# Inverse products on whole sums for every half, and twelve halves' normed rows transposed by DMA

## The diff under test

Every half now multiplies the whole fp32 sums in `acc` with one fp32 `inv_sb`. The step `psplit`, the tiles `acc_hi`, `acc_lo`, `y_low` and `inv_parts`, and one of the 18 staged float loads are gone; the reader of the sums is one VectorE product in place of three operations. For halves 1 to 12 (`BY_DMA`) the step `x2t` is gone: in beat 10, behind the norm, ScalarE and VectorE write the fp16 parts of the rows as they stand into a tile `parts`, and SyncE issues four transposing DMAs for the half, each of 128 rows by 512 fp16 elements, into `x2T_hi` and `x2T_lo`. Each of the four PSUM banks in the ring has a semaphore of its own for its readers.

```diff
-NFLOAT, NCODE, CODE_SLOTS = 18, 35, 5
+NFLOAT, NCODE, CODE_SLOTS, TEMPS = 17, 35, 5, 4
+BY_DMA = range(1, HALVES - 3)
...
-    if beat == 0 and 0 <= n - 3 < HALVES:
+    if beat == 0 and 0 <= n - 3 < HALVES and n - 3 not in BY_DMA:
         steps += [("x2t", n - 3, 0), ("x2t", n - 3, 1)]
...
-    if beat in SPLIT_OF_BEAT and convs and n - 1 not in LIGHT:
-        steps += [("psplit", n - 1, SPLIT_OF_BEAT[beat])]
+    if beat == 10 and n - 2 in BY_DMA:
+        steps += [("x2part", n - 2, 0), ("x2part", n - 2, 1), ("x2dma", n - 2)]
...
+                elif kind == "x2dma":
+                    m, = at
+                    if m == BY_DMA[0]:
+                        sp.wait_ge(code_done, NCODE)
+                        for n in range(CODE_SLOTS):
+                            sp.wait_ge(wd_saved[n], 16 * saves_before[n][NCODE])
+                    if m >= 2:
+                        sp.wait_ge(gate_up_ready, HB * (m - 1))
+                    for part, dst, done in ((0, x2T_hi, x2_hi_done), (1, x2T_lo, x2_lo_done)):
+                        for b in range(2):
+                            sp.wait_ge(done, 2 * (m if part == 0 else by_dma(m)) + b + 1)
+                            sp.dma_start_transpose(dst[:, :, rows(pair_block(m, b))], parts[:, b, part, :]).then_inc(x2t_in, 16)
...
-                elif kind == "psplit":
-                    n, i = at
-                    act.wait_ge(temp_added, temp["mul", n, i, i, 1] + 1)
...
-                    A(acc_hi[:, i % 2, :, :], acc[:, i, :, :], ACT.Copy).then_inc(acc_hi_done, 1)
...
+                elif kind == "x2part":
+                    m, b = at
+                    act.wait_ge(ln_done[LN1], 2 * m + b + 1)
+                    if m > BY_DMA[0]:
+                        act.wait_ge(x2t_in, 64 * by_dma(m))
+                    A(parts[:, b, 0, :], row_tile(m, b), ACT.Copy).then_inc(x2_hi_done, 1)
...
-                elif kind == "psplit":
-                    n, i = at
-                    pool.wait_ge(acc_hi_done, splits[kind, n, i] + 1)
-                    G.tensor_tensor(acc_lo[:, i % 2, :, :], acc[:, i, :, :], f32(acc_hi[:, i % 2, :, :]), ALU.subtract)\
-                     .then_inc(acc_lo_done, 1)
...
-                        if n - 1 in WHOLE:
+                        if n:
                             dve.wait_ge(bank_ready, use["iv", n - 1, i] + 1)
-                        elif n:
-                            dve.wait_ge(acc_lo_done, splits["psplit", n - 1, i] + 1)
...
-                    TT(y_low[:, :, :], sums[:, :, 1, :], y, ALU.mult).then_inc(y_step, 1)
-                    dve.wait_ge(y_step, 2 * number + 1)
-                    TT(y, sums[:, :, 0, :], y, ALU.mult).then_inc(bank_read, 1)
-                    dve.wait_ge(bank_read, k + 1)
-                    TT(y, y, y_low[:, :, :], ALU.add).then_inc(y_step, 1)
+                    sums = bank_of(k)[:, :W].rearrange("p (c t) -> p c t", c=2)
+                    TT(y, sums, y, ALU.mult).then_inc(bank_read[bank_index[k]], 1)
...
+                elif kind == "x2part":
+                    m, b = at
+                    dve.wait_ge(x2_hi_done, 2 * m + b + 1)
+                    TT(parts[:, b, 1, :], row_tile(m, b), parts[:, b, 0, :], ALU.subtract).then_inc(x2_lo_done, 1)
...
                     for c in range(2):
-                        both, high = dst[:, c * W:(c + 1) * W], dst[:, c * W:c * W + P]
...
                         for r in range(2):
-                            mm(both, acc_hi[:, i % 2, r, rows(c)], flat(inv_parts[:, r, :, :]), start=r == 0, stop=False)
-                            last = mm(high, acc_lo[:, i % 2, r, rows(c)], inv_parts[:, r, 0, :], start=False, stop=r == 1)
+                            last = mm(dst[:, rows(c)], acc[:, i, r, rows(c)], inv_sb[:, r, :], start=r == 0, stop=r == 1)
...
-                    if q == 0:
-                        pe.wait_ge(bank_read, use["x2t", m, 1] + 1)
+                    if q == 0 and m in BY_DMA:
+                        pe.wait_ge(x2t_in, 64 * by_dma(m + 1))
+                    elif q == 0:
+                        pe.wait_ge(*read_of(use["x2t", m, 1]))
```

More of the change, by code:

```diff
@@ L127, in beat_steps @@
     products = [(n - 1, j, i) for j, i in PAIRS_OF_BEAT[beat]] if convs else []
-    if beat in EARLY_SPLIT_OF_BEAT and convs and n - 1 in LIGHT and n - 1 not in WHOLE:
-        steps += [("psplit", n - 1, EARLY_SPLIT_OF_BEAT[beat])]
     if u:
@@ L177, in beat_steps @@
     return steps
-STAGE_OF_BEAT = {0: (2, 3), 1: (4, 5, 6), 2: (7, 8), 3: (9, 10), 4: (11, 12), 5: (13, 14), 6: (15, ), 7: (16, ), 8: (17, )}
+STAGE_OF_BEAT = {0: (2, 3), 1: (4, 5, 6), 2: (7, 8), 3: (9, 10), 4: (11, 12), 5: (13, 14), 6: (15, ), 7: (16, )}
 SPEC_OF_BEAT = {(0, 6): 0, (0, 7): 1, (0, 8): 2, (1, 0): 3}
@@ L203, in program @@
             now = beat_steps(n, beat)
-            at = next((k for k, s in enumerate(now) if s[0] in ("psplit", "mul")), len(now)) if n in (1, 2) else len(now)
+            at = next((k for k, s in enumerate(now) if s[0] == "mul"), len(now)) if n in (1, 2) else len(now)
             steps += now[:at] + setup_steps(n, beat) + now[at:]
@@ L227, in build @@
         convs = count(steps, "conv")
-        splits = count(steps, "psplit")
         made = count(steps, "mul", "ln2")
-        two_sums = count([s for s in steps if s[0] == "y" and s[1] not in LIGHT], "y")
         temp = {s: k for k, s in enumerate(s for s in steps if s[0] == "ln2" or s[0] == "mul" and (s[2] or s[4]))}
@@ L238, in build @@
         fwd_hi, fwd_lo = (sb(f"fwd_{n}", [P, 2 * P], F32R) for n in ("hi", "lo"))
-        inv_parts = sb("inv_parts", [P, 2, 2, P], F32R)
+        inv_sb = sb("inv_sb", [P, 2, P], F32)
         filt = sb("filt", [P, TB, 2, D], F32)
@@ L257, in build @@
         acc = sb("acc", [P, TB, 2, W], F32)
-        acc_hi, acc_lo = (sb(f"acc_{n}", [P, 2, 2, W], F32R) for n in ("hi", "lo"))
-        tmp = sb("tmp", [P, 4, 2, W], F32)
+        tmp = sb("tmp", [P, TEMPS, 2, W], F32)
         za_hi, za_lo = (sb(f"za_{n}", [P, 2, L], F32R) for n in ("hi", "lo"))
@@ L264, in build @@
         hid = sb("hid", [P, 2, W], F32)
-        y_low = sb("y_low", [P, 2, P], F32)
+        parts = sb("parts", [P, 2, 2, D], F16)
         hid_hi, hid_lo = (sb(f"hid_{n}", [P, 2, W], F32R) for n in ("hi", "lo"))
@@ L295, in build @@
         gate_up_ready, down_done = sem("gate_up_ready"), sem("down_done")
-        bank_read, made_done = sem("bank_read"), sem("made_done")
+        bank_read, made_done = [sem(f"bank_read{n}") for n in range(4)], sem("made_done")
         temp_added = sem("temp_added")
@@ L302, in build @@
         tap2_done, tap1_done, v1_done = sem("tap2_done"), sem("tap1_done"), sem("v1_done")
-        v_hi_done, acc_hi_done, acc_lo_done = sem("v_hi_done"), sem("acc_hi_done"), sem("acc_lo_done")
-        y_step, z_hi_done, z_lo_done = sem("y_step"), sem("z_hi_done"), sem("z_lo_done")
-        res_biased, x2_hi_done = sem("res_biased"), sem("x2_hi_done")
+        v_hi_done, z_hi_done, z_lo_done = sem("v_hi_done"), sem("z_hi_done"), sem("z_lo_done")
+        res_biased, x2_hi_done, x2_lo_done = sem("res_biased"), sem("x2_hi_done"), sem("x2_lo_done")
+        x2t_in = sem("x2t_in")
         half_down, tail_added, tail_normed = sem("half_down"), sem("tail_added"), sem("tail_normed")
@@ L330, in build @@
                 floats.append((fwd, fwd_hi[:, :], fwd_lo[:, :]))
-        floats.append((inv.rearrange("p (r t) -> p r t", r=2), inv_parts[:, :, 0, :], inv_parts[:, :, 1, :]))
         for kb in range(CB):
@@ L356, in build @@
         gate_codes = {0: down_code[0], 4: down_code[4], 8: down_code[8]}
-        inv_whole = y_low[:, :, :]
         small_w = flat(hid[:ORDER, :, :])[:, :3 * ORDER].rearrange("p (a b) -> p a b", a=3)
@@ L367, in build, with last_use, read_of @@
         wide_ring = [bank[0][:, :], bank[1][:, :], flat(gate_up[0][:, :, :]), flat(gate_up[1][:, :, :])]
-        wide_uses = use["x2t", 0, 0] // 4 * 4
+        wide_uses = use["x2t", 0, 0]
+        bank_index = [k % 4 if k < wide_uses else (k - wide_uses) % 2 for k in range(len(use))]
         def bank_of(k):
-            return wide_ring[k % 4] if k < wide_uses else bank[k % 2][:, :]
+            return wide_ring[bank_index[k]]
+        def last_use(index, k):
+            return max((n for n in range(k) if bank_index[n] == index), default=None)
+        def read_of(k):
+            return bank_read[bank_index[k]], bank_index[:k + 1].count(bank_index[k])
         def row_tile(m, b):
@@ L377, in temp_of @@
         def temp_of(step):
-            return tmp[:, temp[step] % 4, :, :]
+            return tmp[:, temp[step] % TEMPS, :, :]
         def z_of(n, i):
@@ L383, in z_of, with by_dma @@
             return zb_hi[:, i % 2, :, :], zb_lo[:, i % 2, :, :]
+        def by_dma(m):
+            return min(max(m - BY_DMA[0], 0), len(BY_DMA))
         def pair_block(m, b):
@@ L443, in _ @@
                 load_float(k)
-            sp.dma_start(inv_whole, inv.rearrange("p (r t) -> p r t", r=2)).then_inc(inv_in, 16)
```

(69 more changed lines are left out.)

## The program it belongs to

```
x0, x1, v = split(conv3(x @ in_proj_w.T + in_proj_b), 3)   # causal, per channel
k = filter_k(...)                                          # MLP of positions, times a decay
v = fftconv(v * x1, k, filter_bias)                        # convolution along the sequence
x = layernorm(x + (v * x0) @ out_proj_w.T + out_proj_b)
gate, up = silu(qlinear(x, wg)), qlinear(x, wu)            # weights are (code - 128) * scale
x = layernorm(x + qlinear(gate * up, wd))
```

## Where the time went without the edit

| what | value |
|---|---|
| profiled execution, its own time | 1063.65 us |
| its span in the profile | 1061.5 us |
| TensorE busy | 1023.4 us (96%) |
| VectorE busy | 781.3 us (74%) |
| GpSimd busy | 639.2 us (60%) |
| ScalarE busy | 461.2 us (43%) |
| TensorE share of the chain that ended last | 81% |
| granted TensorE clock, mean | 0.987 of full speed |
| DMA queue of the kernel's transfers, share of 16 engines' span | 27.2% |
| load of a block of `wd`, 256 KB, issue to landing, median | 2.6 us |

### Its profile

How to read it: one execution, slowest core, us unless ns; L and a number is a source line. 1 busy time by engine, 2 the same in 40 slices (tenths; PEclk the granted TensorE clock), 3 DMA queues, 4 the chain that set the end, 5 groups by cost and what they waited for, 6 DMA issues and landing times.

```text
span 1061.5 us, 18026 instructions
## 1 busy us (share of the span) xinstructions
PE 1023.4 (96%) x6394; PEld 831.9 (78%) x6394; DVE 781.3 (74%) x1416; ACT 461.2 (43%) x986; POOL 639.2 (60%) x685
## 2 busy tenths in 40 slices
PE   7998799999999999999999999999999999989996
PEld 5577678888888888888888888888888888868774
DVE  6577776877788787777878777787877778775554
ACT  4565344434454443444444444544435444424242
POOL 4578765675757567475756747575674756585210
PEclk9898899999999999999999999999999999999998
DMA  7565202222221312321122222312121212222232
GB/s 233 179 189 186 73 22 70 90 80 61 80 90 41 100 41 80 95 85 50 52 93 76 80 61 80 90 47 93 41 82 59 80 52 64 75 60 81 91 103 75
DMA packets 51783, 89.66 MB, mean 84 GB/s; under 512 B 6314, under 2 KB 11178, under 8 KB 51694
## 3 DMA queue, kind: packets, MB, share of 16 engines
q1 hardware_dynamic: 50930, 88.25, 27.2%
q10 hardware_dynamic: 764, 0.27, 0.1%
HBM read 77.22 MB, written 11.27 MB: 83 GB/s over the span
## 4 chain that ended last, share of the span: by engine, by line
PE 81%; DVE 7%; issue 4%; ACT 3%; POOL 2%; DMA 1%; ACTq 0%; SPq 0%; POOLq 0%; DVEq 0%
PE gate_up L995 12%; PE gate_up L996 12%; PE bank L852 10%; PE bank L854 10%; PE bank L853 10%; PE down L1006 7%; PE down L1007 7%; PE bank L956 3%; PE bank L978 1%; PE spectrum L852 1%; PE spectrum L854 1%; PE spectrum L853 1%; DVE tmp L755 1%; PE bank L909 1%; PE bank L957 1%
## 5 line engine op out<-in xcount | busy, mean ns | idle before, releaser
L602 ACT ACTIVATE hid<-gate_up,gate_scale 128x256 f32<-128x256 f32 x176 | 83.2, 473 | 208.3 <-PE gate_up L996 204.1
L755 DVE TENSOR_TENSOR tmp<-spectrum,filt 128x512 f32<-128x512 f32 x256 | 172.7, 679 | 0.0
L637 POOL TENSOR_TENSOR acc<-acc,tmp 128x256 f32<-128x256 f32 x160 | 124.4, 778 | 78.4 <-DVE tmp L755 68.1
L995 PE MATMUL gate_up<-x2T_hi,wg_sb 128*128 128x256 f16 x704 | 165.1, 275 | 0.0
L996 PE MATMUL gate_up<-x2T_lo,wu_sb 128*128 128x256 f16 x704 | 163.3, 273 | 0.0
L996 PE MATMUL gate_up<-x2T_lo,wg_sb 128*128 128x256 f16 x704 | 163.3, 273 | 0.0
L995 PE MATMUL gate_up<-x2T_hi,wu_sb 128*128 128x256 f16 x704 | 163.2, 273 | 0.0
L852 PE MATMUL bank<-xT_hi,win_hi 128*128 128x512 f32 x360 | 150.2, 417 | 2.9 <-POOL win_lo L620 1.7
L1006 PE MATMUL down<-wd_sb,hid_hi 128*128 128x512 f32 x352 | 147.8, 420 | 4.3 <-DVE hid_lo L842 2.2
L854 PE MATMUL bank<-xT_hi,win_lo 128*128 128x512 f32 x360 | 144.0, 400 | 0.0
L853 PE MATMUL bank<-xT_lo,win_hi 128*128 128x512 f32 x360 | 144.0, 400 | 0.0
(11 more groups left out here) (170 smaller groups left out, 2177.7 us busy)
## 6 DMA issues: line engine op xcount, KB each, us to landing
wd_sb<-wd_scratch SPq DMA_DIRECT2D x176, 256.0 KB, 2.6
xstage<-in_x SPq DMA_DIRECT2D x32, 256.0 KB, 4.3
x<-in_x SPq DMA_DIRECT2D x28, 256.0 KB, 2.7
out<-x SPq DMA_DIRECT2D x28, 256.0 KB, 3.3
x<-in_win SPq DMA_DIRECT2D x12, 256.0 KB, 4.8
acc<-in_decay SPq DMA_DIRECT2D x4, 256.0 KB
x<-in_wout SPq DMA_DIRECT2D x4, 256.0 KB, 2.8
x2T_hi<-in_wu SPq DMA_DIRECT2D x4, 256.0 KB, 4.1
```

The source lines that it names most:

```text
L637: G.tensor_tensor(acc[:, i, 0, :], acc[:, i, 0, :], t[:, 1, :], ALU.subtract)
L755: TT(dst, spectrum[j % 2][:, :, :], k_part, ALU.mult).then_inc(made_done, 1)
L995: mm(dst, w[:, kb, rows(q)], x2T_hi[:, kb, ts], start=kb == 0, stop=False)
```

## Timing with the edit

The kernel now needs 2.3% less time.

The changed kernel takes 1041.55 us (median of four runs, 1040.21 to 1042.65) against 1065.76 us before (1064.36 to 1066.83). The ratio is 0.9773 with a 95% interval of 0.9754 to 0.9792: 24.2 us less, with 22 to 26 us inside the interval. The forecast was 1053 us with a range down to 1046, so the change brought twice what was forecast.

A forecast was written before the change was run, and what follows sets the result against it. The prediction took TensorE to bound the kernel, busy 215.87 of 216.00 us in four middle stages. From 1064.8 us it took 11.8 for transposes, added 1 for inverse products and took 1 for shorter waits: 1053 us, range 1046 to 1071.

The forecast's parts named there:

- Transposes off TensorE: Twelve halves lose their eight transposes on TensorE: 0.98 us a half, 11.8 us in all.
- The DMAs land in time: Transposing DMAs expected to land before the first gate product needing the rows, with about 6.5 us left for them.
- The feared case: Transposing DMAs take 2.5 us or more each, one behind another; TensorE stands still, about 1089 us; slower given 0.17.
- the work taken from VectorE, GpSimd and ScalarE is off the path: Fewer reads of each sum and no splitting of `acc` were to save no time beyond 1 us of shorter VectorE waits.
- The whole product costs more than the split one, 1 us in all: Inverse product on TensorE: 0.89 us whole against 0.87 us split, a loss of about 1 us over 52 products.
- Shorter waits on VectorE, 1 us: Work taken off the other engines may shorten TensorE's few short waits on VectorE, counted as a 1 us gain.

## Looking back

### Why the prediction came out wrong

It gave 1053 us, 11.8 us less; 24.2 us less were measured. The direction and the part about the DMAs held. The step that called the relief of the other engines free failed, and with it the price of the inverse product had the wrong sign.

**Main cause.** The change is two gains of about equal size on TensorE's path. With the whole sums alone (all transposes back on TensorE) the kernel took 1051.96 us, 12.8 us less; with the transposes of twelve halves left out and everything else as before it took 1053.72 us, 11.0 us less. Together that is 23.8 of the 24.2 us. The prediction had the second and put the first at zero: a loss of 1 us by the products and a gain of 1 us by shorter waits.

**Transposes off TensorE: held.** The forecast was 0.98 us a half, 11.8 us in all. The run that left them out shows 0.92 us a half, 11.1 us over the twelve stages that start at a half's first gate activation. The forecast read 0.90 us for the eight records in a half where they held a wait of 0.1 us; every second half has none and takes 0.79 us.

**The DMAs land in time: held.** They land 2.6 us after issue (at most 3.7 us), the last of a half's four 1.0 to 2.1 us before the first gate product, and TensorE never waits for them. The feared case, 2.5 us for each and one behind another, did not come: they are issued and land 1.3 us apart. SyncE, however, spends 1.26 us on the issue of each, against 0.32 us for a load of a block of `wd`, so four take about 5 us. So the time that the forecast had left for the transfers, 6.5 us, went mostly to their issue: 5.0 us pass from the last part written (429.66) to the last landing (434.65), and 3.7 of them until SyncE is through with the fourth issue. The Trainium skill's "Advanced Engine Details and Errata", section "X-Bar Transpose (TRN2)", says "TRN2 transpose DMAs are as fast as regular DMAs". The trace agrees for the time from issue to landing, 2.6 us beside 2.6 us for a plain load of `wd`. It does not for the bytes moved in that time, since the plain load has twice as many, nor for the issue, which is four times as long.

**The step that failed: "the work taken from VectorE, GpSimd and ScalarE is off the path", with 1 us counted for it.** It was read from middle stages, where TensorE is busy 215.87 of 216.00 us, and carried over the whole span. The work is cut into 16 halves, and in the stage that convolves the last of them no input projection is left to fill TensorE: the trace of before has it idle for 4.5 of 48.8 us there, 2.3 us of it in one wait for the low part of a split sum. The split was on the path. With only the last half's sums whole the kernel took 1058.00 us, 6.7 us less, and this stage fell from 48.82 to 42.96 us, with 3.4 us less idle time and 2.5 us less work. The work is mostly that of the four products: split they cost twelve records each (1.4 us), whole eight (0.81 to 0.88 us). The forecast counted 52 split products, those of halves 2 to 14, as does the description of the kernel before; the last half's four, which are split too and in a longer form, were left out. In the changed kernel the stage lasts 42.80 us: a term of 6.0 us that the sum lacked.

**The whole product costs more than the split one, 1 us in all: wrong in sign.** The whole product's eight records were read at 0.89 us against 0.87 us for the split one. The first number, with a gate product behind it, held a late start of the next matmul, and the second, with a down product behind it, left that to the down product. With the same neighbours on either side a whole product takes 0.81 us and the down product behind it 1.02 us, a split one 0.87 and 0.99 us: 0.03 us less for each, about 1.6 us in place of a loss of 1 us.

**Shorter waits on VectorE, 1 us: too small.** In the middle stages whole sums alone gained 4.5 us, of which about 1.5 us are the cheaper products. The other 3.0 us are short waits: 2.1 us fewer at the transposes of x, 1.1 us fewer at the gate product ahead of a down product, 0.7 us fewer at the transposes of the normed rows, and 0.9 us more ahead of the output projection. Putting back VectorE's two operations for each sum in the changed kernel, with its semaphore for each bank kept and nothing of the splitting on ScalarE and GpSimd, cost 6.7 us (1048.26 us); the twelve stages grew by 5.65 us. Of these 3.4 us are the first two waits come back (2.1 and 1.3 us), so they hung on VectorE's work. The other 2.2 us fall ahead of the output projection and go beyond what the kernel before waited there. On what the 0.7 us hung was not tested. TensorE busy to 99.9% did not mean that it waited for nobody: matmul records overlap, and waits of 0.1 to 0.4 us for the next weight load vanish in the busy figure.

**The sum as measured, by the spans:** transposes 11.1 us, whole sums in the middle stages 4.5 us, the last half's stage 6.0 us, 0.3 us at other places, less 0.5 us by which both together give less than each alone: 21.4 us, as between the spans. The traces show where the two overlap: the wait of 0.1 us in every second half's transposes, 0.7 us in all, is gone with whole sums alone and goes with the transposes too, so it stands in both terms; small differences elsewhere leave 0.5 us. The 2.8 us between this and the medians are not placed. In the trace with whole sums alone a further 1.8 us are missing ahead of the twelve stages, which the changed kernel does not show, so by the stages the whole sums are worth 10.8 us and not 12.8.

### What to carry to other kernels

A stage in which an engine is full says nothing of the first and last stages of the same pipeline: before a change's side work is called free, look at the busy time of each stretch there, and at the form that the code has for just those stages. Compare the cost of two forms of a product only with the same instruction behind them, because part of the cost shows as a late start of the neighbour. And count waits from the weight loads' idle time, not from an engine's busy share.

### What the runs showed of the hardware

- A matmul with both operands in full fp32 leaves two records here: 32 matmuls of 128 columns before and 256 after leave 64 and 512 records. Eight records, four such matmuls, take 0.81 us, less than the eight fp32r records of the split form (0.87 us) with half of them 256 columns wide.
- SyncE is taken for 1.26 us (median) by each transposing DMA from SBUF to SBUF of 128 rows by 512 elements of two bytes (128 KB), and for 0.32 us by a plain load of 256 KB; from issue to landing both take 2.6 us.
- The 48 transposing DMAs come with 25,966 more packets (51,783 before, 77,749 after); those under 512 bytes grew by as many (6,314 before, 32,410 after). They take the busy share of the DMA engines in the middle stages from 0.23 to 0.29. The loads of `wd` still land in 2.6 us.
